# A new head, a linear sum added bank by bank, and the last pair's sum formed ahead of its last batch, in a fused correlation, linear and quantised-product kernel

## The chip, the core and the metric

The kernel runs on one NeuronCore of a Trainium2 chip. Its time is the time on the device, in microseconds (us); the number compared is the median over several runs. One of the executions was taken by the hardware profiler, and all rows below are from that one. The engines are TensorE (PE; its weight loads are listed apart as PEld), VectorE (DVE), ScalarE (ACT), GpSimd (POOL) and SyncE (SP), which here only issues DMA. DMA is issued on two queues, SP's and ACT's, and 16 DMA engines work on both.

## What is computed

32 batches of 64 channels by 1024 positions go through two residual blocks. The first multiplies each batch with one of 16 condition matrices and adds an autocorrelation aggregate; where the correlation at lag 0 stands far enough above the others, the softmax over lags is 1 at lag 0, and the aggregate is `y` itself. The second is a linear layer with a batch's own sign matrix added, and then a product with integer weights after rounding to 8 bits with one scale for the whole tensor.

```python
y  = einsum('bct,bcd->bdt', x, cond_weights[itok])
x1 = x + autocorrelation_aggregate(y)            # in the clear case: x + y

lin  = einsum('bsi,oi->bso', x1, W) + b2
diff = einsum('bsi,bio->bso', x1, 2*mask - 1)    # mask: 32 x 1024 x 1024 int32
h    = lin + diff * coeff[:, None, None]

scale = abs(h).max() / 127                       # over all batches
q   = clip(round(h / scale), -127, 127)
out = x1 + bf16(q @ w_int.T) * bf16(scale * w_scale) + bias
```

The masks are 128 MiB of the 157 MB that are read, and each batch uses its own once.

## The kernel before

Two batches make a pair of 128 rows; there are 16 pairs (`PAIRS`, the last is `LAST`). The main loop has 16 steps a pair. In step `s` PE multiplies one chunk of 128 input features of batch 0 (steps 0 to 7) or batch 1 (steps 8 to 15) with that chunk's mask, turned into +1 and -1 (`difference`, two products of 512 columns into the PSUM tile `dif[0]` or `dif[1]`). Numbers are split into a high and a low part, so that `x1` fills all 128 stationary columns as two parts of 64 rows: after 8 steps, half of the rows of `dif` hold the high part and the other half the low part, and the two are added (`scaled_other_part` on ACT, then `both_parts` on DVE, into `h2t`).

The masks come through a ring of 12 chunks (`ring`); SP loads two chunks at a time (`load_mask`, a unit, 1 MiB), as soon as the chunks in the place have been used (`sign_used`). A chunk is converted in place by ACT or by DVE (`convert`; `by_dve` says which), two steps ahead of its use (`LEAD`).

The linear layer's products run between the differences: 16 halves a pair, each of three products (high by high, high by low, low by high) into one of the two banks of `lin`. Half `h` is feature block `h // 2` and bank `h % 2`; halves 0 to 10 run in steps 5 to 15 of the pair, the rest in steps 0 to 3 of the next one. When all 16 are done, DVE adds both banks of `lin` to `h2t` in one instruction (`add_linear`, step 4), and PE may overwrite `lin` only then (`h2_sb`). The sums are transposed by PE (`transpose_h2`), evacuated with the bias added (`evac_h2`), and their maximum is taken (`abs_max`). The steps also hold the next pairs' work: `cond_y` (y = condition matrix times x), the fold, spectrum, squares and correlation that decide whether a row is clear (`screen`), the sum `x1 = x + y` (`make_x1`), its transposition (`transpose_x1`) and the split in high and low (`xt_high` on ACT, `xt_low` on DVE). `x1` of 14 pairs is stored to DRAM and read back at the end.

All engines' instructions are written out by hand, each engine works its own list in order, and semaphores tie them together. A wait therefore also holds up what stands behind it on the same engine.

Around the change:
- The head. SP's queue: `tok`, mask unit 0, four `cond` blocks (each needs an index read from `tok`), then masks, weights (`load_w`) and constants mixed. ACT's queue: x of pairs 0 and 1, the identity and the two tables. PE multiplies dummy data until the first inputs are there (`keep_warm`). GpSimd converts the tables to bf16. Pair 0 goes through `cond_y`, the screen, `make_x1`, eight transposes and the split ahead of the loop. ACT rounds the linear weights to their high part (`weights_high`), DVE subtracts to get the low part (`weights_low`); three blocks ahead of the loop, the others in the steps of pair 0.
- The last pair. Its linear halves run in steps 4 to 14, into the same `lin`. After the last difference ACT and DVE add the two parts of the last batch and then `lin`, half by half; PE transposes, DVE evacuates and takes the maxima. The integer weights are turned to bf16 in the last steps, five blocks on DVE and three on ACT.
- The end of the sum. The maximum over all rows goes through GpSimd; DVE works out the scale; ACT and DVE round pair 0 (first half, then second), and PE starts the 16 pairs' products, which run back to back to the end. `keep_warm` fills PE's time ahead of them.

## Time and profile before

| | us |
|---|---|
| median of 3 runs | 477.74 |
| lowest and highest run | 476.5, 479.29 |
| the profiled execution | 476.04 |
| its span, first to last instruction | 474.2 |

| engine | busy us | share of the span |
|---|---|---|
| PE | 453.2 | 96% |
| PEld | 318.0 | 67% |
| DVE | 310.0 | 65% |
| ACT | 311.9 | 66% |
| POOL | 2.8 | 1% |

How to read it: the profiled execution's time has 1.84 us around its span. Busy times are shares of the whole span and hide that the stages have different limits: a head until the first difference (23 us), 16 pairs until the last one (403 us), a stretch in which the maximum and the scale are worked out (to 414 us) and the integer products (to the end). The ends of PE's instructions are modelled, and a product's length contains the start of the next one, so what PE loses is read from the distances between starts. In a timeline the brackets say how long the engine was idle ahead of the instruction, and what ended that. "SPq" is SP issuing a DMA. L375 is a difference, L392 to L394 the three products of a linear half, L796 `add_linear`, L538 and L782 the conversions of a mask chunk on ACT and DVE, L307 a `keep_warm` product.

### The profile page before, as it was taken

The page shows a single profiled execution, that of the slowest core. Times are in us where ns is not written, and L with a number is a line of the kernel's source. Part 1 is how long each engine was busy: PE and PEld are TensorE (multiplying, and loading weights), DVE is VectorE, ACT ScalarE, POOL GpSimd, SP SyncE. Part 2 cuts the span into 40 slices and gives each one's busy share as a digit, 9 for nine tenths or more (in the row PEclk, how much of TensorE's full clock was granted, in tenths as well). Part 3 has the DMA queues.
Part 4 walks back from the last instruction along what each step waited for, and adds up shares of the span by engine and source line. Part 5 has one row for each costly group of instructions (what it writes and reads, how often), then busy time and mean ns, then how long its engine had stood idle before and what let it go on. Part 6 is the DMA issues. An engine that isn't in the chain of part 4 may idle for free.

```text
span 474.2 us, 5886 instructions
## 1 busy us (share of the span) xinstructions
PE 453.2 (96%) x2080; PEld 318.0 (67%) x2088; DVE 310.0 (65%) x449; ACT 311.9 (66%) x384; POOL 2.8 (1%) x12
## 2 busy tenths in 40 slices
PE   6978999999999999999999999999999989999996
PEld 2446686868686868677777777777777868444442
DVE  1477666667575757584848475757575755778885
ACT  1578767676767676767676768585858474355662
POOL 2000000000000000000000000000000000000000
PEclk9979999999999999999999999999999999999999
DMA  8999999999999999999999999999999991983334
GB/s 308 360 413 417 423 415 422 414 423 413 420 415 407 416 414 418 388 420 377 420 395 420 366 417 411 416 396 424 380 424 363 336 364 51 347 362 135 161 148 179
DMA packets 32266, 173.06 MB, mean 365 GB/s; under 512 B 6242, under 2 KB 6370, under 8 KB 15842
## 3 DMA queue, kind: packets, MB, share of 16 engines
q1 hardware_dynamic: 27474, 156.27, 81.6%
q10 hardware_dynamic: 4752, 16.32, 8.9%
q8 instruction: 17, 0.28, 0.2%
q14 instruction: 23, 0.19, 0.1%
HBM read 156.85 MB, written 15.73 MB: 364 GB/s over the span
## 4 chain that ended last, share of the span: by engine, by line
PE 84%; DVE 6%; DMA 4%; SPq 2%; ACT 2%; issue 1%; DVEq 0%
PE dif L375 21%; PE lin L392 13%; PE lin L393 12%; PE lin L394 12%; PE dif L488 5%; PE ab L316 5%; DMA w_raw<-in_w2t 4%; DVE h2t L796 4%; PE ab L358 3%; PE ab L351 3%; PE lin L488 3%; PE ab L488 3%; PE dif L307 1%; ACT ring L538 1%; PE dif L480 1%
## 5 line engine op out<-in xcount | busy, mean ns | idle before, releaser
L538 ACT ACTIVATE ring<-ring_i 128x1024 fp32r<-128x1024 int32 x160 | 162.9, 1052 | 39.2 <-DMA ring_i<-in_mask 38.0
L375 PE MATMUL dif<-ring,xs 128*128 128x512 f32 x512 | 174.5, 423 | 5.5 <-ACT ring L538 2.4
L375 PEld LDWEIGHTS dif<-ring,xs 128*128 128x128 f32 x512 | 90.3, 191 | 31.6 <-ACT ring L538 8.5
L392 PE MATMUL lin<-w_hi,xw 128*128 128x512 f32 x256 | 102.1, 399 | 2.5 <-DVE h2t L796 2.5
L393 PE MATMUL lin<-w_lo,xw 128*128 128x512 f32 x256 | 100.6, 393 | 0.0
L394 PE MATMUL lin<-w_hi,xs 128*128 128x512 f32 x256 | 100.0, 391 | 0.0
L782 DVE TENSOR_SCALAR ring<-ring_i 128x1024 fp32r<-128x1024 int32 x96 | 64.3, 684 | 6.4 <-DMA ring_i<-in_mask 6.0
L392 PEld LDWEIGHTS lin<-w_hi,xw 128*128 128x128 f32 x256 | 48.2, 188 | 18.8 <-DVE h2t L796 8.6
L394 PEld LDWEIGHTS lin<-w_hi,xs 128*128 128x128 f32 x256 | 48.2, 188 | 10.9
L393 PEld LDWEIGHTS lin<-w_lo,xw 128*128 128x128 f32 x256 | 48.2, 188 | 10.5
L789 DVE SCALAR_TENSOR_TENSOR h2t<-dif,coef,h2t 64x1024 f32<-64x1024 f32 x31 | 39.7, 1279 | 2.6 <-ACT h2t L544 1.9
L544 ACT ACTIVATE h2t<-dif,coef 64x1024 f32<-64x1024 f32 x31 | 34.5, 1113 | 4.9 <-PE dif L375 4.2
L796 DVE TENSOR_TENSOR h2t<-lin,h2t 128x1024 f32<-128x1024 f32 x15 | 18.4, 1225 | 27.1 <-PE lin L394 27.0
L532 ACT ACTIVATE xw<-xs 128x512 fp32r<-128x512 f32 x32 | 19.9, 622 | 21.2 <-PE lin L394 21.2
L669 DVE TENSOR_REDUCE other<-ab 128x1 f32<-128x256 f32 x16 | 6.8, 424 | 35.0 <-PE ab L337 35.0
L316 PE MATMUL ab<-x,cond 128*128 128x512 f32 x56 | 26.4, 593 | 3.1 <-DMA cond<-in_cond_w 3.1
L801 DVE TENSOR_TENSOR h2t<-ab,bias 128x512 f32<-128x512 f32 x32 | 22.0, 686 | 8.9 <-PE ab L358 5.7
L500 ACT ACTIVATE y<-ab 128x1024 f32<-128x1024 f32 x14 | 14.4, 1028 | 19.0 <-PE ab L316 19.0
L662 DVE TENSOR_TENSOR odd<-y 128x512 f32<-128x512 f32 x15 | 10.4, 694 | 24.6 <-ACT y L500 24.6
L759 DVE TENSOR_TENSOR x<-x,y 128x1024 f32<-128x1024 f32 x15 | 18.4, 1226 | 12.2 <-DVE flag L753 11.0
L521 ACT ACTIVATE xs<-ab 128x512 fp32r<-128x512 f32 x32 | 17.4, 597 | 11.9 <-PE ab L351 11.9
L632 ACT ACTIVATE rnd<-h2t,magic,inv_scale 128x1024 f32<-128x1024 f32 (+1 forms) x17 | 19.9, 1181 | 7.1 <-DVE inv_scale L899 7.1
(105 smaller groups left out, 435.5 us busy)
## 6 DMA issues: line engine op xcount, KB each, us to landing
ring_i<-in_mask SPq DMA_DIRECT2D x128, 1024.0 KB, 12.2
x<-in_x ACTq DMA_DIRECT2D x15, 512.0 KB, 7.9
back<-x_scratch SPq DMA_DIRECT2D x14, 512.0 KB, 10.9
out<-back SPq DMA_DIRECT2D x14, 512.0 KB, 2.6
x_scratch<-x ACTq DMA_DIRECT2D x13, 512.0 KB, 7.6
w_raw<-in_w2t SPq DMA_DIRECT2D x8, 512.0 KB, 15.3
w_words<-in_wqt SPq DMA_DIRECT2D x2, 512.0 KB, 7.8
cond<-in_cond_w SPq DMA_DIRECT2D x32, 16.0 KB, 10.8
```

The costliest lines, as they stand in the source:

```text
L316: mm = pe.matmul(dst[:, i, :], cond[m % 2][:], x_of(m)[:, i * HALF:(i + 1) * HALF], start=True, stop=True)
L375: mm = pe.matmul(dif[par][:, i, :], lhs, ring[:, t % R, i * HALF:(i + 1) * HALF], start=(c == 0), stop=(c == KC - 1))
L392: pe.matmul(lin[:, i, :], xw[:, k, :], w_hi[:, k, cols], start=(k == 0), stop=False)
L393: pe.matmul(lin[:, i, :], xw[:, k, :], w_lo[:, k, cols], start=False, stop=False)
L394: mm = pe.matmul(lin[:, i, :], lo, w_hi[:, k, cols], start=False, stop=(k == KC - 1))
L488: mm = pe.matmul(dst[:, i, :], q8[:, b, k, :], w_bf(k)[:, i * HALF:(i + 1) * HALF], start=(k == 0), stop=(k == KC - 1))
L538: nc.scalar.activation(ring[:, t % R, :], ring_i[:, t % R, :], ACT.Copy, scale=2.0, bias=-1.0)\
L544: nc.scalar.activation(h2_of(b // 2)[r, :].rearrange("p (n c) -> p n c", n=2), dif[b % 2][other_rows], ACT.Copy, scale=coef[other_rows, b: ...
L782: nc.vector.tensor_scalar(ring[:, t % R, :], ring_i[:, t % R, :], 2.0, -1.0, ALU.mult, ALU.add)\
L789: nc.vector.scalar_tensor_tensor(out=part, in0=dif[b % 2][r], scalar=coef[r, b:b + 1], in1=part, op0=ALU.mult, op1=ALU.add).then_inc(s_sb, 1)
L796: nc.vector.tensor_tensor(rows, lin[:], rows, ALU.add).then_inc(h2_sb, 1)
L801: nc.vector.tensor_tensor(h2t[:, o, ks, :], quarters(bank), bias2[:, ks].unsqueeze(2).broadcast_to([P, 4, P]), ALU.add).then_inc(ht_sb, 1)
```

## The change

The diff has three parts.

The head. SP issues the two `cond` blocks of pair 0 ahead of mask unit 0, and masks and weights in the order of their first use; `coef`, `bias2` and `wsc` go to ACT's queue, `bias_row` and the last two weight blocks are issued inside pair 0. GpSimd rounds the weights to their high part in place of ACT; DVE's subtractions are spread over pair 0 and the first step of pair 1. `make_x1(0)` adds in two halves with a count each (`x1_half`), `transpose_x1(0)` waits for one half at a time, and the first difference waits for one half of the split (steps 0 to 3), the fifth for the other. The first four chunks are converted ahead of the loop (`SIGNS_AHEAD`), and in pair 0 ACT converts more of them (`DVE_FIRST`). The first `x1` store moves from step 7 to step 14. The warm-up has 10 products in place of 16.

The linear sum by banks. The halves come in another order (`HALVES`), so that bank 0 is complete at half 12 (`LOW_DONE`, step 1 of the next pair), and `add_linear` adds each bank by itself (steps 2 and 4); PE waits for the bank that it is about to overwrite.

The last pair. Its linear halves run in steps 1 to 11 (`LAST_HALVES`, `last_linear`), bank 0 into a bank of `ab`, bank 1 into `lin`. GpSimd has cleared the 64 rows of `h2t` that belong to the last batch; DVE adds the two linear banks (`add_last_linear`, steps 11 and 12), and PE transposes that sum in step 13, without the last batch's differences. After the last difference ACT and DVE copy one bank of `dif[1]` each (`last_dif`), PE multiplies each 128-column block of it with a 128x64 matrix that holds the last batch's coefficient at the places of both parts (`both_rows`), which adds the parts, scales them and transposes them in one, and DVE adds the result to the transposed sum and takes the maxima of those 64 columns. The integer weights are split five on ACT, three on DVE. `keep_warm` has 2 and 20 products in place of 12 and 32. The loads of `x1` wait for the last linear product.

```diff
+HALVES = ((0, 0), (1, 0), (0, 1), (1, 1), (2, 0), (2, 1), (3, 0), (3, 1),
+          (4, 0), (4, 1), (5, 0), (6, 0), (7, 0), (5, 1), (6, 1), (7, 1))
+LOW_DONE = HALVES.index((7, 0))
 DVE_STEPS = (1, 3, 4, 12, 13, 15)
+DVE_FIRST = (1, 13, 15)
+SIGNS_AHEAD = 4
 def by_dve(t):
-    return (t - LEAD) % STEPS in DVE_STEPS
+    return (t - LEAD) % STEPS in (DVE_STEPS if t >= STEPS + LEAD else DVE_FIRST)
...
+LAST_HALVES = {1: (0,), 2: (1,), 3: (2, 3), 4: (4,), 5: (5, 6), 6: (7,), 7: (8, 9), 8: (10,), 9: (11, 12), 10: (13,),
+               11: (14, 15)}
...
             sp.dma_start(tok[:], itok.rearrange("(a n) -> a n", a=1)).then_inc(tok_in, 16)
-            load_mask(0)
             sp.wait_ge(tok_in, 16)
             sp.wait_ge(pool_const, 2)
-            for pair in range(2):
-                load_cond(pair, 0)
-                load_cond(pair, 1)
+            load_cond(0, 0)
+            load_cond(0, 1)
+            load_mask(0)
+            load_cond(1, 0)
+            load_cond(1, 1)
             load_mask(1)
             load_w(0)
             load_mask(2)
-            sp.dma_start(coef[:], ...).then_inc(const_in, 16)
-            sp.dma_start(bias2[:], b2).then_inc(const_in, 16)
             load_w(1)
+            load_mask(3)
             load_w(2)
-            load_mask(3)
+            load_mask(4)
             load_w(3)
-            sp.dma_start(bias_row[:], ...).then_inc(bias_in, 16)
+            load_mask(5)
             load_w(4)
-            load_mask(4)
             load_w(5)
-            load_w(6)
-            load_mask(5)
-            load_w(7)
-            sp.dma_start(wsc[:], ...).then_inc(scale_in, 16)
...
+                    if p == 0 and s == 1:
+                        sp.dma_start(bias_row[:], ...).then_inc(bias_in, 16)
+                    if p == 0 and s == 3:
+                        load_w(6)
+                        load_w(7)
...
             def transpose_x1(n):
-                pe.wait_ge(x1_sb, n + 1)
+                if n > 0:
+                    pe.wait_ge(x1_sb, n + 1)
...
                 for half in range(2):
+                    if n == 0:
+                        pe.wait_ge(x1_half, half + 1)
...
             def linear(p, h):
-                k, i = h // 2, h % 2
-                if h == 0:
-                    wait(pe, h2_sb, p)
+                k, i = HALVES[h]
+                if k == 0:
+                    wait(pe, h2_sb, 2 * p - 1 + i)
...
+            def last_linear(h):
+                i, k = h // KC, h % KC
+                if h == 0 or h == KC // 2:
+                    pe.wait_ge(xw_sb, 2 * LAST + h // 4 + 1)
+                if h == KC:
+                    pe.wait_ge(h2_sb, 2 * LAST)
+                dst = (ab[:, 0, :], lin[:, 1, :])[i]
...
+                    if s == 13 and p == LAST:
+                        pe.wait_ge(before_last_sb, 2)
+                        pe.wait_ge(ht_sb, 2 * LAST)
+                        for half in range(2):
+                            for c in range(4):
+                                mm = pe.transpose(quarters(half)[:, c, :], h2t[:, LAST, 4 * half + c, :], eye[:])
+                            mm.then_inc(ht_mm, 1)
...
-            keep_warm(12, dif[0][:, 0, :], table)
...
+            keep_warm(2, dif[0][:, 0, :], table)
+            pe.wait_ge(rows_sb, 2)
+            for half, there in enumerate([last_dif0_sb, last_dif1_sb]):
+                pe.wait_ge(there, 1)
+                for k in range(4 * half, 4 * half + 4):
+                    mm = pe.matmul(lin[:, half, (k % 4) * C:(k % 4 + 1) * C], last_dif[:, k * P:(k + 1) * P],
+                                   both_rows[:], start=True, stop=True)
+                mm.then_inc(last_t, 1)
+            keep_warm(20, dif[0][:, 0, :], table)
...
-            def add_linear(o):
+            def add_linear(o, i):
                 dve.wait_ge(s_sb, 2 * o + 2)
-                dve.wait_ge(lin_mm, o + 1)
-                rows = h2_of(o).rearrange("p (n c) -> p n c", n=2)
-                nc.vector.tensor_tensor(rows, lin[:], rows, ALU.add).then_inc(h2_sb, 1)
+                dve.wait_ge((lin_low, lin_mm)[i], o + 1)
+                cols = slice(i * HALF, (i + 1) * HALF)
+                nc.vector.tensor_tensor(h2_of(o)[:, cols], lin[:, i, :], h2_of(o)[:, cols], ALU.add).then_inc(h2_sb, 1)
...
+            dve.wait_ge(sign_used, CHUNKS)
+            nc.vector.tensor_copy(last_dif[:, HALF:L], dif[1][:, 1, :]).then_inc(last_dif1_sb, 1)
+            for half in range(2):
+                ks = slice(4 * half, 4 * half + 4)
+                dve.wait_ge(last_t, half + 1)
+                nc.vector.tensor_tensor(h2t[:, LAST, ks, C:P],
+                                        lin[:, half, 0:4 * C].rearrange("p (k r) -> p k r", k=4),
+                                        h2t[:, LAST, ks, C:P], ALU.add)\
+                    .then_inc(ht_sb, 1)
...
+            for k in range(KC):
+                if k == 0:
+                    pool.wait_ge(table_sb, 4)
+                wait(pool, w_hi_sb, k)
+                pool.wait_ge(w_in[k], 16)
+                nc.gpsimd.tensor_copy(w_hi[:, k, :], w_raw[:, k, :]).then_inc(w_hi_sb, 1)
+            pool.wait_ge(w_hi_sb, KC)
+            nc.gpsimd.memset(h2_of(LAST)[C:P, :], 0.0).then_inc(zero_rows, 1)
```

## Rows read from the trace of the kernel before

**Rows 1.** The page's first part: busy us, share of the span, instructions.

```profile
PE 453.2 (96%) x2080; PEld 318.0 (67%) x2088; DVE 310.0 (65%) x449; ACT 311.9 (66%) x384; POOL 2.8 (1%) x12
```

**Rows 2.** Windows: us, busy PE, PEld, DVE, ACT, POOL, PEclk, DMA share, GB/s.

```profile
60.00:83.50 23.50, 23.32 (x111) 17.66 (x110) 15.38 (x22) 16.66 (x22) 0.00 (x0) 1.00 1.02 418
...
367.50:391.00 23.50, 21.43 (x101) 17.02 (x100) 15.36 (x21) 14.68 (x20) 0.00 (x0) 1.00 0.91 349
```

**Rows 3.** Timeline of PE, then DVE, around one linear sum: start, length, instruction.

```profile
245.14 0.71 PE L375 MATMUL dif<-ring,xs 128*128 128x512 f32 x2
246.03 0.50 PE L392 MATMUL lin<-w_hi,xw 128*128 128x512 f32 x1 [0.18 <-DVE h2t L796]
246.37 0.40 PE L393 MATMUL lin<-w_lo,xw 128*128 128x512 f32 x1
...
248.56 0.71 PE L375 MATMUL dif<-ring,xs 128*128 128x512 f32 x2
249.11 0.39 PE L392 MATMUL lin<-w_hi,xw 128*128 128x512 f32 x1
...
244.75 1.23 DVE L796 TENSOR_TENSOR h2t<-lin,h2t 128x1024 f32<-128x1024 f32 x1 [1.93 <-PE lin L394]
...
248.84 0.42 DVE L669 TENSOR_REDUCE other<-ab 128x1 f32<-128x256 f32 x1 [2.27 <-PE ab L337]
```

**Rows 4.** Mask tile `ring_i`: landing time; ACT's waits and PE's use, in timelines.

```profile
DMA to landing us min/median/max: 6.0/12.2/21.9
...
47.73 1.06 ACT L538 ACTIVATE ring<-ring_i 128x1024 fp32r<-128x1024 int32 x1 [2.05 <-DMA ring_i<-in_mask]
...
235.90 1.06 ACT L538 ACTIVATE ring<-ring_i 128x1024 fp32r<-128x1024 int32 x1 [2.51 <-DMA ring_i<-in_mask]
...
352.56 1.06 ACT L538 ACTIVATE ring<-ring_i 128x1024 fp32r<-128x1024 int32 x1 [1.83 <-DMA ring_i<-in_mask]
...
51.00 0.63 PE L375 MATMUL dif<-ring,xs 128*128 128x512 f32 x2
...
238.84 0.39 PE L375 MATMUL dif<-ring,xs 128*128 128x512 f32 x1
...
356.18 0.63 PE L375 MATMUL dif<-ring,xs 128*128 128x512 f32 x2
```

**Rows 5.** Timeline of the head (SP and PE), and a window of it.

```profile
2.96 4.33 SPq L241 DMA_DIRECT2D cond<-in_cond_w  x4
...
9.90 1.96 PE L316 MATMUL ab<-x,cond 128*128 128x512 f32 x4 [3.07 <-DMA cond<-in_cond_w]
...
20.03 1.23 PE L351 MATMUL ab<-eye,x 128*128 128x128 f32 x8
...
23.01 1.16 PE L375 MATMUL dif<-ring,xs 128*128 128x512 f32 x4 [0.46 <-issue]
...
16.00:18.00 2.00, 1.97 (x9) 0.85 (x7) 0.88 (x4) 0.57 (x1) 0.00 (x0) 1.00 0.42 139
```

**Rows 6.** Timeline of GpSimd in the head.

```profile
8.00 0.61 POOL L960 CAST fwd<-fwd_in 128x512 bf16<-128x512 f32 x1
```

**Rows 7.** Timeline of PE at the start of the last pair.

```profile
383.10 0.73 PE L375 MATMUL dif<-ring,xs 128*128 128x512 f32 x2 [0.69 <-ACT ring L538]
385.21 1.20 PE L375 MATMUL dif<-ring,xs 128*128 128x512 f32 x4 [1.37 <-DVE ring L782]
```

**Rows 8.** Timeline from the last difference to the first integer product.

```profile
403.28 1.25 ACT L622 ACTIVATE h2t<-dif,coef 64x512 f32<-64x512 f32 x2 [6.31 <-PE dif L375]
...
407.61 7.07 PE L307 MATMUL dif<-inv 128*128 128x512 bf16 x31
...
409.74 0.17 DVE L883 TENSOR_REDUCE amax<-amax_cols 128x1 f32<-128x17 f32 x1
...
413.00 0.43 DVE L916 TENSOR_SCALAR q<-rnd 128x512 bf16<-128x512 f32 x1
...
414.52 1.89 PE L480 MATMUL dif<-w_bf_a,q 128*128 128x512 bf16 x8
```

217 lines of the change are left out of this document (123 added, 94 removed).

## The prediction

> **What bounds the kernel now.** I read the page's first part, then the windows by stage, then the stream of TensorE (PE) in one pair, then the landings of the masks, then the two ends. PE is busy 96% of the span and no other engine over two thirds [rows 1], so time is won only where PE waits or idles. The windows show a second resource that is as full: in a middle pair (23.5 us) the DMA engines are busy all the time at 418 GB/s, and only in the last pairs, when no x is loaded any more, they fall to a share of 0.91 [rows 2]. What PE loses in a middle pair is one wait: after two products of `dif` at 245.14 the next `lin` starts at 246.03, 0.89 later, where the same step behind other small products takes 0.55 (248.56 to 249.11); its successor follows after 0.34 in place of 0.23. That is 0.34 + 0.11 = 0.45 us a pair, and the wait is for DVE's addition of `lin` to `h2t`, 1.23 us, which itself waits for the last `lin` product [rows 3].
>
> How near is the mask stream to being the bound? At the same point of a pair ACT stands idle until a mask lands: at 47.73, 235.90 and 352.56; PE takes that mask at 51.00, 238.84 and 356.18, so 3.3, 2.9 and 3.6 us later, of which the conversion takes 1.06 [rows 4]. Masks land 12.2 us after issue [rows 4], while 1.05 MB at 418 GB/s is 2.5 us: each load stands behind four others. If DMA were faster than PE this line would empty over 14 pairs and the slack would grow to most of the ring; it doesn't (47.73 to 235.90 is 8 pairs of 23.52; PE's 51.00 to 238.84 is 8 pairs of 23.48). I read this as DMA and PE running at the same pace, DMA a hair slower. **So a faster PE alone gains no more than the slack**, about 2 us.
>
> **The change, part by part.** All sums go against the profiled execution: 476.04 us, span 474.2 and 1.84 around it. The median of the runs shown, 477.74, is 1.70 above; I add it at the end.
>
> *Head, start.* The first `cond` blocks are issued at 2.96 and one every 1.3 us, but behind mask 0, and PE's first `y` product waits for them until 9.90 [rows 5]. Ahead of mask 0 they can land between 4.7 (second block issued) and 9.9; I take the middle, 7.2, a gain of 2.7. Pair 0 by halves: from the first transpose (20.03) to the first difference (23.01) are 2.98 us [rows 5] with eight transposes, two ACT copies and two DVE subtractions in line; one half of each is about 1.6, and half an addition falls away ahead of it: 1.6 less in all, between 1 and 2. PE then starts pair 0 some 4.3 us earlier, near 18.7. Fewer warm-up products (10 for 16) cost nothing as long as the first `y` waits for a DMA.
>
> *Head, what is late next.* Pair 0 then runs at the pace of the masks: with all queued DMA ahead of it mask 8 landed at 47.73, and pair 1 can't start before that plus 1.1. The reorder takes no byte away before mask 16; it defers two blocks of weights and the first `x1` store by some masks. What it may win for good is idle DMA time: between 16 and 18 us the engines moved 139 GB/s at a share of 0.42 [rows 5], 1.3 us lost, where by byte count the 128-byte and 32-byte pieces of `coef` and `bias2` come up in SP's queue. They go to ACT's queue, beside large loads. Ends: 0 (the loss moves along) and 1.3; I take 0.8. SP's queue: `bias_row`, w6 and w7 now sit between mask loads that wait for `sign_used`, so they are issued once PE has done 2 and 4 steps; they are needed at the end of pair 0, 25 us on.
>
> *GpSimd rounds the weights.* Eight ACT copies leave ACT's queue, where their waits for DMA held up the conversions behind them; for them ACT takes the conversions 5, 6 and 14 from DVE, at 1.06 each, and does 2 early, all beside PE's wait for masks. GpSimd's only comparable row is a cast of 128x512 in 0.61 [rows 6], so 1.25 for 1024, ends 0.6 (no slower than the half) and 6 (a form that no row shows); 8 x 1.25 = 10 us over a stretch of 25 in which the weights land anyway. At 1.25 this is covered. DVE's subtractions wait for GpSimd now, with the screen of pair 1 queued behind them; the last stands ahead of pair 1's step 1. The Trainium skill speaks against this part: "SBUF — State Buffer", section "Who interferes with whom", says that a DVE instruction with two SBUF inputs, or one in its two-port mode, and a GpSimd instruction that reads SBUF exclude each other for the whole instruction. No row shows both engines at work, so the trace can't say; by the rule 8 roundings would hold DVE up for as much as 10 us of pair 0, the first step towards the slower rival below.
>
> *Linear sum by banks.* `lin`'s low half is complete at step 1 of the next pair, and its addition (about 0.69, half of 1.23 and a start) runs three steps before PE writes that half again; the high half has three steps, too. The 0.45 goes in pairs 1 to 14: 6.3 us if nothing else is late. What is late next is the mask. PE would run 23.02 us a pair against DMA's 23.5, so the slack of [rows 4] is used up within some four pairs, sooner with the earlier start. At 238.84 PE can come 1.8 us earlier (2.9 less 1.1), at 356.18 2.5; other masks within a pair differ by half a us, so I take **2.0 for head and loop together, and 0.8 for the idle DMA time**. In pair 14 the stream has slack again (no loads of x), so its own 0.45 counts in full. If DMA were no bound, head and loop would give 4.3 + 6.3.
>
> *Last pair.* PE stalls at 383.10 and 385.21, printed as 0.69 and 1.37 idle [rows 7]; since ends are modelled (rows 3's 0.34 is printed as 0.18) it is 2.1 to 2.6. Both come from conversions behind the batch sums on ACT and DVE with no `lin` to fill in. The change puts conversions first and `lin` from step 1, on another bank, so I count 2.5. It also puts eight transposes into step 13 (1.23 for eight, 20.03 [rows 5]; 1.0 by starts), out of the tail: net 1.5, ends 0.5 (they wait for DVE's second addition) and 1.8.
>
> *Tail.* From PE's last difference (ACT starts at 403.28, [rows 8]) to the end of the row-maximum's reduction it is 6.63 us (409.74 + 0.17): two ACT copies, four DVE sums, transposes, two bias sums, two maxima in line. After: DVE is through with the 64-row maximum at 0.7 behind the end and copies its half bank until 1.35 (ACT's half banks take 1.25 for two, [rows 8]); PE's four small products 0.5 (eight transposes take 1.23, [rows 5]); two additions and two maxima of 256 columns at 0.42 each (reduction at 248.84, [rows 3]), the first addition hidden: 1.35 + 0.1 + 0.5 + 3 x 0.45 + 0.25 = 3.55. That is 3.1 less, ends 2.3 and 3.4. Then the first product: its first half is rounded at 413.43 (413.00 + 0.43), but PE stood in 31 recorded warm-up products from 407.61 on (7.07 us) and began at 414.52 [rows 8]. Twenty of them end before the new time, so 0.8 more is won: **3.9**, ends 2.5 and 4.2. The product phase behind it is PE's own and moves along. What else is moved is covered: ACT's last two integer weights, after its half bank, take two conversions' time (1.06) and are there 2.8 behind the end, ahead of the product at 7.1; the loads of `x1` start earlier, since they wait for the last `lin`; GpSimd's clearing of 64 rows and DVE's 64-column `both_rows` are single small instructions on engines that idle there.
>
> **The sum.** 2.0 + 0.8 + 0.45 + 1.5 + 3.9 = 8.65: 467.4 for the profiled execution, 469.1 for the median.
>
> **The rivals.**
> - *The masks are no bound* (DMA speeds up when asked earlier). For: 418 GB/s against 8.39 + 1.05 MB a pair would be 22.6 us. Against: the slack that doesn't grow in 8 pairs. A rule of the Trainium skill fits the slower pace: "DMA: Bandwidth & Descriptors", section "Why a DMA increments its semaphore by 16 and not by 1", says that a load is there only when each of its 16 engines is done, so the mean rate isn't the one that counts; no row here parts the engines. Then 4.3 + 6.3 + 1.5 + 3.9 = 16.0: 461.7. Chance 0.12.
> - *The masks bind harder*: ACT waits in line for each mask and its other work (the evacuations that PE needs) comes late with it, so head and loop give nothing: 0.45 + 1.5 + 3.9 = 5.85, 471.9; with the tail at its lower end 473.3. Chance 0.16.
> - *The change does nothing of size*: the above, and the ends at their worst, since DVE reaches the half bank late and step 13's transposes stall: 0.5 + 1: 476.2. Chance 0.07.
> - *Slower*: GpSimd and DVE shut each other out, or the cast to this form is slow. The weights' chain starts near 10 us; with r us for each rounding the last low part is there at 10 + 8r + 1.3, and PE needs it at 52.2 to be where it was (51.00 and one step). Each us beyond costs one, less 5.9 in the loop (13 x 0.45, free then) and 5.4 in the end. It decides from r = 6.5, five times [rows 6]; at r = 8 it is 23 - 11.3 = 11.8 slower, 489.5. Chance 0.05.
>
> **How the numbers follow.** Forecast 0.60 at 469.1, its own range 466.8 (DMA idle time in full, ends of last pair and tail) to 471.2. The range leaves out the slower case, the nothing case and half of the first rival: 461.5 to 473.5. A measurement of this kernel tells 0.5%, 2.4 us, from no change (runs from 476.5 to 479.29). Faster: 0.60 + 0.12 + 0.16 = 0.88; same 0.07; slower 0.05.
>
> **What would show it.** Right: pair periods still near 23.5 up to pair 13 with PE idle put down to mask conversions in place of the addition of `lin`; ACT's waits for masks at the same times less about 0.8; pair 1 starting 2 to 3 us earlier, not 4.3; no stall at the start of the last pair; 3.5 us from the last difference to the maximum. Wrong: periods near 23.0 from pair 2 on (first rival); GpSimd roundings of 2 us and more, or DVE's subtractions well above 1.23; a granted clock of 0.5 in the product phase, since there are fewer warm-up products.

## The result, and the profile after

The changed kernel takes 471.19 us (median of six runs, 470.76 to 471.67) against 477.37 for the kernel before: a ratio of 0.9866, 95% interval 0.9846 to 0.9886. The forecast was 469.1. The profiled execution takes 470.88 us where 467.4 was forecast, a gain of 5.16 us in place of 8.65. The medians differ by 6.18: the profiled execution of the kernel before, 476.04, lies below all of its six timed runs (476.5 to 479.29), so about 1 us of that gain isn't seen in the profiles. The ends gave about what the sum said; the head gave nothing, and most of what follows asks why.

The page's first part: busy us, share of the span, instructions. PE's share is what it was [rows 1].

```profile
PE 449.6 (96%) x2069; PEld 317.8 (68%) x2076; DVE 313.0 (67%) x464; ACT 308.2 (66%) x380; POOL 15.7 (3%) x21
```

Timelines of SP and PE in the head: start, length, instruction, idle before and releaser.

```profile
2.95 1.86 SPq L268 DMA_DIRECT2D cond<-in_cond_w  x2
4.85 0.59 SPq L262 DMA_DIRECT2D ring_i<-in_mask  x1
...
1.45 3.65 PE L335 MATMUL dif<-warm 128*128 128x512 bf16 x10 [1.45 <-DVE warm L890]
10.68 3.75 PE L344 MATMUL ab<-x,cond 128*128 128x512 f32 x4 [5.58 <-DMA cond<-in_cond_w]
...
22.41 1.34 PE L382 MATMUL ab<-eye,x 128*128 128x128 f32 x8
...
24.70 1.74 PE L407 MATMUL dif<-ring,xs 128*128 128x512 f32 x6
```

The blocks are issued first and yet come later: the first `y` product starts at 10.68, before it was 9.90, and takes 3.75 us in place of 1.96 [rows 5]. Pair 0 starts at 24.70, before at 23.01. The windows show what the DMA engines did meanwhile (us, busy PE, PEld, DVE, ACT, POOL, granted clock, DMA share, GB/s).

```profile
2.00:7.00 5.00, 3.09 (x10) 0.95 (x7) 0.00 (x0) 1.28 (x1) 1.21 (x3) 1.00 0.91 310
7.00:10.00 3.00, 0.00 (x0) 0.00 (x0) 0.00 (x0) 0.00 (x0) 0.31 (x1) 0.59 0.28 85
10.00:16.00 6.00, 5.32 (x12) 2.07 (x12) 0.87 (x2) 0.77 (x2) 0.00 (x0) 0.63 1.01 416
16.00:18.00 2.00, 1.63 (x12) 0.78 (x12) 0.85 (x2) 0.98 (x3) 0.99 (x1) 1.00 1.02 424
```

The dip that stood at 16 to 18 us before [rows 5] is gone, but from 7 to 10 us the engines now run at a share of 0.28: 2.2 us of transfers are lost where 1.2 were lost before. PE, idle from 5.10 to 10.68, comes back at a granted clock of 0.50 (10.70 to 14.40; 1.2 in place of 2.4 GHz), and the product takes 3.75.

The starts of pairs 1, 2, 6, 7, 14 and 15 on PE:

```profile
49.87 0.63 PE L407 MATMUL dif<-ring,xs 128*128 128x512 f32 x2
...
76.85 0.63 PE L407 MATMUL dif<-ring,xs 128*128 128x512 f32 x2
...
169.00 0.63 PE L407 MATMUL dif<-ring,xs 128*128 128x512 f32 x2
192.54 0.62 PE L407 MATMUL dif<-ring,xs 128*128 128x512 f32 x2
...
356.58 0.63 PE L407 MATMUL dif<-ring,xs 128*128 128x512 f32 x2
381.38 0.84 PE L407 MATMUL dif<-ring,xs 128*128 128x512 f32 x3
```

From 76.85 to 169.00 are four pairs of 23.04: the waits for `lin`'s bank are gone. From 169.00 on a pair takes 23.54. Pair 14 starts at 356.58 where it started at 356.18 [rows 4]: head and loop together have lost 0.40. (Pair 2 starts 2.31 later than before, and pairs 2 to 13 take 1.91 less.) What PE waited for before, the conversions wait for now: the view of waits (us in total, times, longest) has, before and after,

```profile
ACT ring L538 <- DMA ring_i<-in_mask: 38.0, 34, 2.5
...
ACT ring L586 <- DMA ring_i<-in_mask: 61.6, 42, 4.3
```

and DVE's wait for masks has grown from 6.0 to 21.9. Pair 1 has a loss of its own. It took 26.98 us; the timelines of GpSimd, DVE and PE show the last rounding of a weight, its low part, and the product that waits for it:

```profile
43.92 4.40 POOL L1053 CAST w_hi<-w_raw 128x1024 fp32r<-128x1024 f32 x2 [7.59 <-DMA w_raw<-in_w2t]
...
52.56 1.23 DVE L883 TENSOR_TENSOR w_lo<-w_raw,w_hi 128x1024 fp32r<-128x1024 f32 x1
...
53.94 0.47 PE L424 MATMUL lin<-w_hi,xw 128*128 128x512 f32 x1 [2.29 <-DVE w_lo L883]
...
56.48 1.20 PE L407 MATMUL dif<-ring,xs 128*128 128x512 f32 x2
```

The wait costs more than itself. Behind it the granted clock is 0.67 on average from 54 to 58 us, and two products of a difference take 1.20 where they took 0.63 at 49.87. Of the 3.9 us that pair 1 takes over 23.04, by the distances between starts, 2.4 are the wait; the other 1.5 I put down to the lower clock.

At the end, the same stretch as [rows 8]:

```profile
401.67 0.60 ACT L669 ACTIVATE last_dif<-dif 128x512 f32<-128x512 f32 x1 [3.76 <-PE dif L407]
...
402.41 1.97 PE L515 MATMUL lin<-both_rows,last_dif 128*128 128x64 f32 x16 [0.33 <-ACT last_dif L669]
...
405.53 0.17 DVE L967 TENSOR_REDUCE amax<-amax_cols 128x1 f32<-128x18 f32 x1
...
408.80 0.43 DVE L1000 TENSOR_SCALAR q<-rnd 128x512 bf16<-128x512 f32 x1
...
409.37 1.89 PE L528 MATMUL dif<-w_bf_a,q 128*128 128x512 bf16 x8 [0.67 <-DVE q L1000]
```

The last difference ends at 401.63 (before 403.24). From there to the first integer product it is 7.74 us, before 11.28 (403.24 to 414.52): 3.54 gained. The last pair, from its first difference to its last one's start, takes 19.86 (381.38 to 401.24) where it took 21.51 (to 402.85). Its start before:

```profile
381.34 0.84 PE L375 MATMUL dif<-ring,xs 128*128 128x512 f32 x3
```

That is 1.65 gained.

So the gain of the profiled executions is: head and loop -0.40, pair 14's own wait 0.36 (25.17 to 24.81), last pair 1.65, tail 3.54; together 5.15 of 5.16.

The -0.40 is not firm. tail_only, below, has the head of the kernel before, and its pair 2 starts at 75.78, not at 74.54: two profiles of one head lie 1.2 us apart. PE's clock differs in them: after an idle time of 3.48 us the first `y` product of tail_only takes 2.55 us and the eight warm-up products behind it 3.03, at a granted clock of 0.77 and 0.61 on average; the kernel before, after 3.07 us, has 1.96 and 1.89 at full clock. So head and loop gave nothing of size; whether they gave or lost half a microsecond isn't shown.

### The profile page after: what moved, and what is told of

It reads as the page before. It is cut to its first block, busy times and chain, and to the rows that moved or that the text cites. A ratio compares the mean times of both kernels' runs of the same rounds, so it can differ in the third digit from the quotient of the medians.

```text
span 469.1 us, 5904 instructions
## 1 busy us (share of the span) xinstructions
PE 449.6 (96%) x2069; PEld 317.8 (68%) x2076; DVE 313.0 (67%) x464; ACT 308.2 (66%) x380; POOL 15.7 (3%) x21
## 4 chain that ended last, share of the span: by engine, by line
issue 76%; PE 14%; DMA 5%; DVE 1%; POOL 1%; ACT 1%; SPq 1%; POOLq 0%; DVEq 0%
PE dif L536 5%; DMA w_raw<-in_w2t 3%; PE lin L536 3%; PE ab L536 3%; DMA cond<-in_cond_w 1%; POOL w_hi L1053 1%; PE ab L344 1%; PE dif L528 1%; PE dif L335 1%; PE lin L344 0%; DVE odd L710 0%; POOL h2t L1055 0%; DVE xs L828 0%; DMA tok<-in_itok 0%; SPq L265 0%
## 5 line engine op out<-in xcount | busy, mean ns | idle before, releaser
L586 ACT ACTIVATE ring<-ring_i 128x1024 fp32r<-128x1024 int32 x163 | 165.8, 1052 | 62.3 <-DMA ring_i<-in_mask 61.6
L424 PE MATMUL lin<-w_hi,xw 128*128 128x512 f32 x240 | 94.6, 394 | 2.5 <-DVE w_lo L883 2.3
L425 PE MATMUL lin<-w_lo,xw 128*128 128x512 f32 x240 | 94.7, 395 | 0.0
L426 PE MATMUL lin<-w_hi,xs 128*128 128x512 f32 x240 | 94.3, 393 | 0.0
L841 DVE TENSOR_SCALAR ring<-ring_i 128x1024 fp32r<-128x1024 int32 x93 | 63.9, 692 | 22.3 <-DMA ring_i<-in_mask 21.9
L424 PEld LDWEIGHTS lin<-w_hi,xw 128*128 128x128 f32 x240 | 45.3, 189 | 13.3 <-issue 2.7
L426 PEld LDWEIGHTS lin<-w_hi,xs 128*128 128x128 f32 x240 | 45.3, 189 | 10.3
L425 PEld LDWEIGHTS lin<-w_lo,xw 128*128 128x128 f32 x240 | 45.2, 188 | 10.3
L344 PE MATMUL ab<-x,cond 128*128 128x512 f32 x56 | 28.5, 634 | 5.6 <-DMA cond<-in_cond_w 5.6
L860 DVE TENSOR_TENSOR h2t<-ab,bias 128x512 f32<-128x512 f32 x32 | 21.9, 687 | 9.1 <-PE ab L389 5.7
L855 DVE TENSOR_TENSOR h2t<-lin,h2t 128x512 f32<-128x512 f32 x30 | 20.6, 689 | 4.5 <-PE lin L426 3.9
L828 DVE TENSOR_TENSOR xs<-ab,xs 128x512 fp32r<-128x512 f32 x32 | 20.5, 682 | 1.6 <-ACT xs L569 1.6
```

Source lines behind the costliest of these rows:

```text
L344: mm = pe.matmul(dst[:, i, :], cond[m % 2][:], x_of(m)[:, i * HALF:(i + 1) * HALF], start=True, stop=True)
L424: pe.matmul(lin[:, i, :], xw[:, k, :], w_hi[:, k, cols], start=(k == 0), stop=False)
L425: pe.matmul(lin[:, i, :], xw[:, k, :], w_lo[:, k, cols], start=False, stop=False)
L426: mm = pe.matmul(lin[:, i, :], lo, w_hi[:, k, cols], start=False, stop=(k == KC - 1))
L586: nc.scalar.activation(ring[:, t % R, :], ring_i[:, t % R, :], ACT.Copy, scale=2.0, bias=-1.0)\
L841: nc.vector.tensor_scalar(ring[:, t % R, :], ring_i[:, t % R, :], 2.0, -1.0, ALU.mult, ALU.add)\
```

## The experiments

The theory after this reading: the mask transfers bound the loop, as forecast; the new head takes DMA time away, and that eats what the banks give. It has three parts to be tested: what each part of the change is worth, whether the transfers are the bound, and what makes the DMA engines idle.

### The parts one by one

**tail_only**: the kernel before, with the last pair and the tail of the change (`last_linear`, `add_last_linear`, the product with `both_rows`, the last pair's order of conversions and sums).

> The kernel before with the last pair and the tail of the change alone; head, rounding on ScalarE and the linear sum's order are those of before. Theory A (the gain of 6.2 us is the last pair's 1.65 and the tail's 3.54, and head and banks together gave only what is left): 477.4 - 5.2 = 472.2 us, last pair 19.9 instead of 21.5 us, last difference to first product 7.7 instead of 11.3 us. Rival B (the tail's gain needs the earlier sum by banks, or half of it is noise of one profile): 473.5 us or more. Rival C (tail and last pair are all that the change gives, head and banks cancel): 471.2 us, as the changed kernel.

Measured: 472.14 us, ratio 0.9870 (0.9848 to 0.9892); last pair 19.86. Theory A holds to 0.1 us. The two ends make up nearly the whole change (0.9866, 0.9846 to 0.9886): by time alone the rest of it can't be told from nothing.

**old_head**: the changed kernel with the head of before.

> The changed kernel with the head of before (order of loads, weights rounded by ScalarE, pair 0 not by halves); sum by banks, last pair and tail are those of the change. Theory A (the new head leaves the DMA engines nearly idle from 7 to 10 us, the masks come 1.2 to 2.3 us later, and that takes away what the banks gain): masks land as in the kernel before, the banks give 1.5 to 2.2 us until the masks' slack is used up, so 477.4 - 5.2 - 1.8 = 470.4 us, 0.8 us below the changed kernel; periods near 23.05 in the first pairs, then 23.5. Rival B (the new head does bring some of its gain): 471.7 us or more, above the changed kernel. Rival C (banks give nothing): 472.2 us, as the tail alone, with periods of 23.5 throughout.

Measured: 469.86 us, ratio 0.9834 (0.9805 to 0.9864). Starts of pairs 2, 5, 6 and 15:

```profile
74.19 0.63 PE L400 MATMUL dif<-ring,xs 128*128 128x512 f32 x2
...
143.33 0.63 PE L400 MATMUL dif<-ring,xs 128*128 128x512 f32 x2
166.86 0.63 PE L400 MATMUL dif<-ring,xs 128*128 128x512 f32 x2
...
379.80 0.84 PE L400 MATMUL dif<-ring,xs 128*128 128x512 f32 x3
```

Three pairs of 23.05, then 23.53: the same turn, one pair earlier, and the last pair starts 1.6 us before that of the changed kernel. The median is 2.3 below the tail alone and 1.3 below the whole change. The intervals of the ratios overlap, and the 1.6 us at the last pair are little more than the 1.2 by which two profiles of one head differ. So the new head, as it stands, is no gain; that it is a loss of about 1 us is likely, but not shown.

### Is it the transfers?

**nostore_after** and **nostore_before** take the same 512 KB a pair out of both kernels:

```diff
             def load_x(pair):
                 if pair > 2:
-                    act.wait_ge(x1_stored[pair % 2], 16 * (pair // 2))
+                    act.wait_ge(xb_sb, pair - 1)
...
             def store_x1(n):
                 act.wait_ge(xb_sb, n + 1)
-                act.dma_start(x1_dram[n], x_of(n)[:]).then_inc(x1_stored[n % 2], 16)
```

> The changed kernel without the 14 stores of x1 (512 KB a pair); at the end x itself is read back, so the output lacks the aggregate and the bias for 14 pairs, and every other instruction stays. Theory A (the loop is held to the rate at which masks come, from the pair at which their slack is used up): 512 KB at some 418 GB/s are 1.25 us a pair, so the transfers need 22.3 us instead of 23.5 and TensorE's own 23.03 decides: periods of 23.03 in pairs 2 to 13, mask margins that do not fall; 8 pairs x 0.5 = 4 us less, about 467.2 us. Rival B (the period of 23.5 is ScalarE's or VectorE's turn, or the stall of a sum's bank, and not the transfers): periods stay at 23.5 from pair 6, 471.2 us.

> The kernel before without its 14 stores of x1, in the same way (x is read back, so the output lacks the aggregate and the bias for 14 pairs). Theory A (before was held by TensorE and its 0.45 us of waits for the banks a pair, not by the transfers, though both lie near 23.5): periods stay at 23.47, 477.6 us, mask margins grow. Rival B (before was already held by the transfers, and the banks gained nothing by themselves): periods fall to 23.0, some 12 x 0.45 = 5.4 us less, 472.3 us.

Measured: 466.47 (0.9767, interval 0.9734 to 0.9799) and 477.51 (1.0007, 0.9988 to 1.0026). Pairs 2, 14 and 15 of the changed kernel without stores, and its wait of ACT:

```profile
75.94 0.63 PE L405 MATMUL dif<-ring,xs 128*128 128x512 f32 x2
...
352.22 0.63 PE L405 MATMUL dif<-ring,xs 128*128 128x512 f32 x2
377.02 0.84 PE L405 MATMUL dif<-ring,xs 128*128 128x512 f32 x3
```

```profile
ACT ring L584 <- DMA ring_i<-in_mask: 7.2, 6, 4.2
```

Pairs 3 and 14 of the kernel before without stores, and its wait for the bank:

```profile
99.29 0.63 PE L373 MATMUL dif<-ring,xs 128*128 128x512 f32 x2
...
357.46 0.63 PE L373 MATMUL dif<-ring,xs 128*128 128x512 f32 x2
```

```profile
PEld lin L390 <- DVE h2t L793: 8.6, 14, 0.6
```

This pair is the plainest evidence in the study. The same transfers taken away gain 4.7 us (471.19 to 466.47) in one kernel and nothing in the other. After: twelve pairs of 23.02 (75.94 to 352.22), and of ACT's 61.6 us of waits 7.2 are left. Before: eleven pairs of 23.47 as ever, with its 14 waits for the bank. Before was held by PE and its bank, after is held by DMA; the two limits lie 0.1 us a pair apart, which is why one profile of the kernel before could not tell them. Whether the stores count by their bytes alone, or also because they write while the other transfers of the loop read, isn't shown.

### What idles the DMA engines in the head

**mask_first** moves one line:

```diff
             sp.dma_start(tok[:], itok.rearrange("(a n) -> a n", a=1)).then_inc(tok_in, 16)
+            load_mask(0)
             sp.wait_ge(tok_in, 16)
...
             load_cond(0, 1)
-            load_mask(0)
```

> The changed kernel with one line moved: mask 0 is issued before the wait for the token list, as in the kernel before, and so ahead of the blocks of pair 0. Theory A (the idle time of the DMA engines at 7 to 10 us comes of the small blocks being queued with no large transfer ahead of them): mask 0 lands near 7, the share of the DMA engines at 7 to 10 us rises, all later masks land 1 to 2 us earlier, the blocks land no later than 11; 471.2 - 1.2 = 470.0 us. Rival B (the blocks' own row of small transfers holds the queues wherever it stands): the idle stretch stays, at another time, masks land as in the changed kernel; 471.2 us. Rival C (pair 0 starts later, by the 1.3 us that mask 0 takes, and the loop passes this on): 472.5 us.

**const_later** moves three, the loads of `coef`, `bias2` and `wsc`, behind `load_x(2)` on the same queue:

```diff
             load_x(1)
-            act.dma_start(coef[:], ...); act.dma_start(bias2[:], ...); act.dma_start(wsc[:], ...)
...
             load_x(2)
+            act.dma_start(coef[:], ...); act.dma_start(bias2[:], ...); act.dma_start(wsc[:], ...)
```

> The changed kernel with the three small broadcast loads (coef, bias2, wsc) moved on ScalarE's queue behind the load of pair 2's x. Theory A (their packets of 4 to 128 bytes stand between the blocks of pair 0 and make them late, and the masks bound the loop): blocks land 1 us or more earlier than 8.1 and 10.5, first y product at 9.7 or earlier instead of 10.68, masks 0.5 to 1 us earlier; 470.6 us, as the loop is held to the masks. Rival B (the head is on the path with its full length): 469.9 us or less. Rival C (the blocks are late by their own small packets): they land at 8 and 10.5 as before, 471.2 us.

Measured: 470.46 (0.9845, 0.9824 to 0.9867) and 468.87 (0.9809, 0.9788 to 0.9831). Two windows of mask_first, then two of const_later:

```profile
7.00:9.00 2.00, 0.00 (x0) 0.00 (x0) 0.00 (x0) 0.00 (x0) 1.33 (x3) 1.00 1.00 376
9.00:12.00 3.00, 0.90 (x1) 0.50 (x2) 0.00 (x0) 0.00 (x0) 0.19 (x1) 1.00 0.27 77
```

```profile
7.00:10.00 3.00, 1.30 (x3) 0.68 (x4) 0.00 (x0) 0.00 (x0) 0.59 (x1) 0.97 0.96 340
...
24.00:30.00 6.00, 2.14 (x10) 1.23 (x11) 3.03 (x5) 3.06 (x5) 1.04 (x1) 0.74 0.94 350
```

With mask 0 ahead the idle stretch isn't filled, it moves from 7 to 9 us on, which is rival B's half; what theory A has of it is that later masks land 1.0 us sooner (unit 9 at 50.3 for 51.3). With the three small loads away it is gone, although the blocks still run there: 0.28 becomes 0.96. So it is the small loads, not the blocks, that idle the engines: 128 pieces each, of 128, 32 and 4 bytes. (Two of the three read the same bytes 128 times; whether that matters or the size alone wasn't tested.) The blocks come sooner, too: they land at 7.4 and 8.6 for 8.1 and 10.5, and the first `y` product starts at 8.70. At 24 to 30, beside a full line of masks and weights, the same loads cost 6 x (1.02 - 0.94) = 0.5 us of transfers. The Trainium skill has the general rule, "DMA: Bandwidth & Descriptors", section "Rules for kernel authors": many small transfers should be one large one, since below 64 KB a transfer is mostly overhead; the trace agrees, with some 2 us for 20 KB in all.

By its median const_later fits rival B (469.9 us or less), by its profile theory A: the profiled run (470.34) is the slowest of its five, and starts the last pair at 380.84, 0.5 before the changed kernel. What the faster runs did there isn't shown. One new wait is: ACT stands 4.51 us at 26.94 until `bias2` is there.

**head_best1** and **head_best2** go on from const_later: the small loads are awaited only where they are used, 16 warm-up products, weights 6 and 7 loaded earlier, the bias row later; in the second, ScalarE rounds weights 6 and 7.

```diff
-                    if p == 0 and s == 1:
+                    if p == 0 and s == 7:
                         sp.dma_start(bias_row[:], ...)
-                    if p == 0 and s == 3:
-                        load_w(6)
-                        load_w(7)
+                    if p == 0 and s in (1, 3):
+                        load_w(6 + s // 2)
```

> The changed kernel with its head mended: the three small loads behind the load of pair 2's x and awaited only where they are used, 16 warm-up products again, weights 6 and 7 loaded 2 and 4 us earlier and their low parts made in pair 0, the bias row later. Theory A (masks bound the loop, so a faster head is worth only the DMA time that it no longer leaves idle): pair 2 starts at 73.5 to 74.5 instead of 76.85, but the masks' slack is used up earlier and the last pair starts where it does with the small loads alone moved (380.8): 468.5 us, within 0.7. Rival B (the head is worth its full time): pair 2's 3 us come through to the end, 466 us. Rival C (GpSimd's casts of weights 6 and 7, now in the middle of VectorE's steps, stall pair 1 as before): pair 2 starts near 76.8.

> As the mended head, but ScalarE rounds weights 6 and 7 (two of the eight casts), where GpSimd's two casts took 4.3 us beside VectorE's additions in the changed kernel. Theory A (those two casts are long because GpSimd and VectorE slow each other, and a cast of ScalarE's is 1.0 us): pair 1 no longer waits for the low part of weight 7, pair 2 starts up to 1 us earlier than with GpSimd, the end within 0.5 us of the mended head, as the masks decide. Rival B (the casts wait for their loads alone): pair 2 starts at the same time as in the mended head.

Measured: 469.98 (0.9840, 0.9814 to 0.9866) and 469.87 (0.9843, 0.9818 to 0.9867). Neither tells much of what it was made for (pair 2 starts at 77.75 and 77.57, so the rounding engine made no difference there), as the edit had a fault of its own. Timeline of DVE in the second:

```profile
49.25 1.23 DVE L839 TENSOR_TENSOR x<-x,bias_row 128x1024 f32<-128x1024 f32 x1 [6.62 <-DMA bias_row<-in_bias]
```

The bias row came 10 us later, DVE stood 6.62 us for it with a conversion queued behind, and pair 2 started at 77.6, like rival C's 76.8 but for another cause. Yet the time is below the changed kernel's: 0.7 us later at pair 2, the second starts its last pair at 380.06, as its periods stayed at 23.03 for eight pairs (to 261.77), so that its line of masks must have been fuller. That fits theory A.

**head_mended** puts the bias row and the weights back in their order and keeps the rest (`const_in` awaited at steps 9 and 10, 16 warm-up products, weights 6 and 7 rounded by ScalarE at step 13).

> The mended head with the one step that cost it time put right: the bias row and weights 6 and 7 are loaded in the order of the changed kernel again (the bias row landed at 49 us in the two kernels before, and VectorE waited 6.6 us for it in pair 0, so that pair 2 started at 77.6). Small loads later and awaited at their use, 16 warm-up products, weights 6 and 7 rounded by ScalarE. Theory A (masks bound the loop): pair 0 starts near 21, pair 2 between 71.5 and 73.5, 3 to 5 us earlier than in the changed kernel, but the periods turn to 23.5 within the first five pairs, and the last pair starts at 379.5 to 380.5: 469.2 us, within 0.8. Rival B (a head's gain comes through): the last pair starts at 377 and the time is 466.5 us.

Measured: 470.45 (0.9847, 0.9821 to 0.9874), 0.45 above the upper end of the expectation. Warm-up and first `y` product, then the starts of pairs 0, 2, 10 and 15:

```profile
1.45 6.56 PE L335 MATMUL dif<-warm 128*128 128x512 bf16 x16 [1.45 <-DVE warm L895]
8.53 1.96 PE L344 MATMUL ab<-x,cond 128*128 128x512 f32 x4 [0.52 <-DMA cond<-in_cond_w]
...
20.55 0.78 PE L407 MATMUL dif<-ring,xs 128*128 128x512 f32 x2
...
73.26 0.63 PE L407 MATMUL dif<-ring,xs 128*128 128x512 f32 x2
...
261.67 0.62 PE L407 MATMUL dif<-ring,xs 128*128 128x512 f32 x2
...
380.21 0.84 PE L407 MATMUL dif<-ring,xs 128*128 128x512 f32 x3
```

Here is the head that the change meant to be: the `y` product at 8.53 and at full clock, pair 0 at 20.55, pair 2 at 73.26, 3.6 us ahead of the changed kernel. Of these 3.6, 1.2 are left at the last pair. The period is 23.55 from pair 2 on (188.41 over eight pairs), with no pair of 23.0 among them. In time it isn't told apart from the changed kernel (0.9866), nor clearly from const_later, whose head is the worse one; why that one's median is 1.6 lower stays open.

**mended_nostore** takes the stores out of this kernel, as above.

> The mended head without the stores of x1 (x is read back, so the output lacks the aggregate and the bias for 14 pairs). Theory A: with 1.25 us of transfers a pair less the masks bind nowhere, periods are 23.03 from pair 2 on, and now the head comes through: pair 2's start (72.5 against 75.94 in the changed kernel without stores) is passed on to the end, 466.5 - 3.4 = 463.1 us. Rival B (the mended head starts earlier but loses it in the loop for another reason): 466.5 us, as the changed kernel without stores.

Measured: 462.33 (0.9678, 0.9651 to 0.9704); pairs 2 and 15:

```profile
71.68 0.63 PE L405 MATMUL dif<-ring,xs 128*128 128x512 f32 x2
...
372.86 0.84 PE L405 MATMUL dif<-ring,xs 128*128 128x512 f32 x3
```

With the transfers out of the way the head comes through: 4.26 us earlier at pair 2 than nostore_after, 4.16 at pair 15, 4.14 in the time. The same head is worth 0.7 us (471.19 to 470.45, not clear of noise) where masks bind and 4.1 where they don't.

### What the transfers are made of, and a way round them

**mended_nocond** leaves the blocks' loads of pairs 2 to 15 out of the mended head.

```diff
-                    if s == 2 and m < PAIRS:
-                        load_cond(m, 0)
-                    if s == 4 and m < PAIRS:
-                        load_cond(m, 1)
```

> The mended head without the loads of the blocks of pairs 2 to 15 (28 loads of 16 KB in packets of 256 bytes); these pairs use the blocks of pairs 0 and 1, so 14 pairs of the output are of other blocks. It asks what the loop's 23.5 us of transfers a pair are made of, where 9.44 MB at 418 GB/s would be 22.6. Theory A (small packets cost no more than their bytes beside full queues, 32 KB of 9.44 MB or 0.08 us a pair, and the rest of the 0.9 us is elsewhere): periods stay at 23.4 to 23.6 through pairs 2 to 10, 469.5 us or more. Rival B (packets of 256 bytes hold a queue far beyond their bytes, as the three small loads did in the head): periods fall to 23.1 or less, some 11 x 0.45 = 5 us less, 465.5 us.

Measured: 466.67 (0.9758, 0.9722 to 0.9793). Pairs 2 and 10:

```profile
73.43 0.62 PE L403 MATMUL dif<-ring,xs 128*128 128x512 f32 x2
...
259.72 0.63 PE L403 MATMUL dif<-ring,xs 128*128 128x512 f32 x2
```

Eight pairs of 23.29 against 23.55: 0.26 us a pair for 32 KB, over three times what its bytes take at 418 GB/s (the 28 issues on SP's queue go with them). It lies between the two theories: the packets of 256 bytes do cost, but the period doesn't fall to 23.1, and 22.6 for the bytes is still 0.7 away. The semaphores' own record shows where to look. A load counts up its semaphore 16 times; these are the 16 times of mask unit 64, in us, in two kernels:

```
head_mended    205.4 205.5 205.6 205.6 205.6 205.7 205.8 205.9 206.0 206.0 206.0 206.1 206.3 206.9 207.0 212.2
nostore_after  204.0 204.0 204.1 204.1 204.2 204.3 204.5 204.5 204.5 204.5 204.5 204.6 204.7 204.9 204.9 205.6
```

Over units 16 to 109 the sixteenth comes a median of 5.2 us after the fifteenth in the mended head, 5.4 in the changed kernel and 0.4 without stores. Fifteen of a mask's sixteen counts are there, and one lags; ACT converts unit 64 of the mended head from 212.24 on, right behind the last. This is the rule of the Trainium skill that the prediction named for its first rival ("DMA: Bandwidth & Descriptors", section "Why a DMA increments its semaphore by 16 and not by 1"), and the trace agrees. The lag isn't a sign of which resource holds, though: the kernel before, held by PE, has 3.6 as well, and 0.4 without its stores. It goes with the stores, and not with the blocks (4.9 in mended_nocond). Which engine lags and why isn't shown by any view here, and that the lagging share is what makes 23.55 out of 22.6 is a reading, not shown.

**mended_defer** uses the finding that stores in the bound stretch cost time: `x1` of pairs 0 and 1 stays in slots 15 and 14 of `h2t`, free until pair 15 and 14, and is stored from there in pairs 13 and 14, where no other store runs and the masks have slack.

```diff
-                nc.vector.tensor_tensor(x_of(n)[:], x_of(n)[:], bias_row[:], ALU.add).then_inc(xb_sb, 1)
+                kept = h2_of(LAST - n) if n < 2 else x_of(n)[:]
+                nc.vector.tensor_tensor(kept, x_of(n)[:], bias_row[:], ALU.add).then_inc(xb_sb, 1)
...
-                    if s == 15 and n < X1_KEPT:
+                    if s == 15 and 1 < n < X1_KEPT:
                         store_x1(n)
-                    if s == 14 and p == 0:
+                    if s == 14 and p == LAST - 2:
+                        store_x1(1)
+                    if s == 6 and p == LAST - 1:
                         store_x1(0)
...
                     if s == 9:
+                        if p >= LAST - 1:
+                            act.wait_ge(x1_stored[LAST - p], 16 * (X1_KEPT // 2))
                         scaled_other_part(2 * p)
```

> The mended head, and the x1 of pairs 0 and 1 (with the bias) is kept in the free slots 15 and 14 of h2t and stored only in pairs 13 and 14, where the masks' margin has been 4 to 6 us. Nothing is left out. Theory A (transfers before pair 14 set the loop's end): two stores of 1.25 us leave the bound stretch, so the last pair starts 2.0 to 2.5 us earlier than with the mended head alone, 467.0 us. Rival B (the stores, wherever they stand, come back as a wait: pair 14's masks, or ScalarE that waits for the store before it overwrites a slot): 469.2 us or more.

Measured: 468.08 (0.9802, 0.9778 to 0.9826); its last pair starts at

```profile
378.59 0.84 PE L407 MATMUL dif<-ring,xs 128*128 128x512 f32 x3
```

1.6 us before the mended head's, short of the 2.0 to 2.5 expected, since pair 14 took 25.35 in place of 24.84: a part of rival B (PE waits 0.56 us for a mask's conversion there, at 356.25). In time it is 2.4 below the mended head and 3.1 below the changed kernel, whose interval (0.9846 to 0.9886) doesn't touch this one's. Of the kernels that leave nothing out it has the lowest median, but const_later (468.87; 0.9809) can't be told apart from it.

## Why the prediction was right and where it was wrong

**The bound: right.** "DMA and PE running at the same pace, DMA a hair slower" and "a faster PE alone gains no more than the slack" are what the two kernels without stores, the turn from 23.04 to 23.54 at pair 6 and the mended head show. The slack was used up after four pairs, as forecast. The rival in which masks are no bound needed 23.0 throughout.

**Head and loop: 2.8 forecast, -0.4 measured.** Here the prediction failed. Two terms of its sum stand for it.
- *Idle DMA time, +0.8.* The step took the loss at 16 to 18 us for one that vanishes beside large loads. The ends, 0 and 1.3, left out the third case: that the small loads go to a place where nothing large is behind them. Ahead of mask 0 they cost 2.2 us of transfers in place of 1.2, and mask unit 9 lands at 51.3, before at 50.2: the term came out near -1.1. const_later shows that the step's reason was right, and the place wrong.
- *The slack, +2.0.* With its old head the kernel started pair 14 at 355.02. That is 1.2 ahead of the profile of the kernel before and 2.5 ahead of tail_only's, so 2.0 is neither confirmed nor refuted.

Two more steps set the start of pair 0, forecast near 18.7 and measured at 24.70. By the prediction's own account that start doesn't count in the sum, as the masks bind.
- *The blocks at 7.2.* They were issued from 2.95 on but stood behind 1.6 MB that ACT had issued by 2.60, and then among the small loads. The `y` product came at 10.68, outside the bounds of 4.7 and 9.9, which looked at SP's queue alone. Without the small loads it came at 8.70.
- *"Fewer warm-up products cost nothing."* PE stood idle for 5.58 us and the next product ran at half clock: 3.75 for 1.96, 1.8 us. With 16 products and an idle time of 0.52 the mended head has 1.96.

All kernels in which masks bind, with pair 2 at anything from 73.3 to 77.8, start the last pair between 379.8 and 381.4, unless transfers are taken out or moved.

**Halves of pair 0: 1.6 forecast, 0.7 measured.** From the first transpose to the first difference it is 2.29 (22.41 to 24.70), before 2.98.

**GpSimd: the price right, the cover not.** A rounding takes 1.04 alone (1.25 forecast), and 1.2 to 2.2 beside DVE. The last two lie where pair 1 needs them: 2.29 us of PE's wait, and the lower clock behind it. Its price at the end wasn't tested by itself; of the 3.6 us that the mended head is ahead at pair 2, 1.2 are left at the last pair.

Of the signs against the prediction that it named, one is there: three of the eight roundings take 2.1 to 2.2 us. DVE's subtractions take 1.22, and the granted clock is full in the product phase (0.99 from 409 us on). Of the signs for it, pair 1 starts 1.1 us earlier (49.87 for 51.00) in place of 2 to 3.

**Banks: right.** 23.47 became 23.04, 0.43 of 0.45, as long as masks were there; pair 14 gave 0.36.

**Last pair: right**, 1.65 for 1.5; there is no stall at its start. **Tail: 3.54 for 3.9.** From the end of the last difference to the end of the maximum 4.07 in place of 3.55: "PE's four small products 0.5" is the mis-sized term. A half is eight recorded instructions of 64 columns, and both halves, one behind the other, take 1.97. DVE's half bank was there at 1.28, forecast 1.35. The step to the first product gave 0.94, forecast 0.8.

The time came out at the upper edge of the forecast's own range, 466.8 to 471.2, inside it by 0.01 us, and is nearer to the rival in which masks bind harder (471.9) than to the forecast. That it lies inside is luck. The range isn't the sum of the ends that the prediction names, either: the better ends (0.5 + 0.3 + 0.3) give 468.0 and the worse ones (0.8 + 1.0 + 1.4) 472.3. That rival's sum, nothing from head and loop, is what happened; its reason isn't, since old_head has 23.05 in pairs 2 to 4, where tail_only has 23.47, and its median is 2.3 us lower (the intervals overlap): the loop does give something when the head doesn't take it.

## What to carry to other kernels

When two resources run at the same pace, one profile can't say which one holds; take the same bytes out of the kernel before and after, and the one that moves is held by them. A faster start is worth only what it adds to the scarcer resource's running time, so in a loop bound by transfers ask of each edit of the head when the DMA engines idle, not when the first product starts. Put loads of tiny pieces behind large ones that are already queued, and move bytes out of the bound stretch before you speed up what waits for them.

## What the runs showed of the hardware that was not expected

- Three loads of 128 pieces each, 20 KB together, leave the DMA engines at a share of 0.28 for 3 us when no large load stands beside them (const_later, with these loads later: 0.96 in the same window).
- A wait of PE can cost about as much again in clock. In the changed kernel 5.58 us idle were followed by 3.75 for 1.96, 1.79 us (at 43.61) by a `y` product of 3.52, and 2.29 us by a pair of products of 1.20 for 0.63. The idle time alone doesn't decide it: after 3.07 us the kernel before kept its full clock.
- GpSimd and DVE do slow each other. In const_later the addition of the bias, 1.21 us in every later pair, took 2.00 and 2.05 beside two roundings of 1.74 and 2.52, which take 1.04 alone. In the changed kernel it was GpSimd that lost: a rounding of 2.24 beside the same addition in 1.21. The two additions in const_later are

```profile
44.17 2.00 DVE L836 TENSOR_TENSOR x<-x,bias_row 128x1024 f32<-128x1024 f32 x1
...
46.71 2.05 DVE L836 TENSOR_TENSOR x<-x,bias_row 128x1024 f32<-128x1024 f32 x1
```

  The Trainium skill's rule that the prediction weighed ("SBUF — State Buffer", section "Who interferes with whom": a DVE instruction with two SBUF inputs and a GpSimd one that reads SBUF exclude each other) agrees with these rows; its size here was some 1 us an instruction on one side or the other, not 10 us in all.
- With the stores of `x1` in the loop one of the 16 shares of a mask comes 3.5 to 5.4 us (median) behind the other fifteen, whether PE or the transfers hold the loop; without them 0.4 (nostore_before, nostore_after) and 1.2 (mended_nostore).
